# Two attention blocks of 32-token sequences: turns, norms and gate placed on other engines

### Which function is being tuned?

```python
# layer 0: 16 heads of 8
norm = maximum(norm2(x) * 128**-0.5, EPS); h = x / norm * norm_w
h = h * scale[:, None, :] + shift[:, None, :]        # scale, shift from cond
attn = where(mask == 0, -inf, q @ k.T * 8**-0.5); p = softmax(where(all_inf, 0, attn))
x = x + (p @ v) @ proj_w.T + proj_b
x = x + mlp(adaln(x))                                # silu(x1) * x2, 128 -> 2*512 -> 128
# layer 1: four attentions of 16 heads with fixed biases
nx = ln(x) * (1 + sc_m) + sh_m
o1..o4 = mha(nx, wq_m, wk_m, wv_m, wo_m, bias_m)
gate = softmax(concat(o1..o4) @ fus_wg + fus_bg)
x = x + g_m * ((gate_1*o1 + ... + gate_4*o4) @ fus_wo)
nx2 = ln(x) * (1 + sc_f) + sh_f
return x + g_f * ((silu(nx2 @ w1) * (nx2 @ w3)) @ w2)
```

### What was edited?

- The attention blocks and the attention outputs are turned by VectorE in 32x32 blocks, from SBUF to SBUF. TensorE's identity products and ScalarE's copies for them are gone. Heads and sequences lie in another order in the blocks, the values' product is one of 128 wide rows instead of sixteen small ones, and a step of the second attention is one attention (m), no longer one row group (r).
- Layer norm statistics, the modulation of z, a and f, and the four gate products move from VectorE to ScalarE; GpSimd adds the gated parts and scales the rows of the three norms.
- The count of attended keys per sequence is dropped from the mask; fully masked sequences get the same constant added on all keys.
- x1 has three buffers, x2 and x3 four. The order of all engines' calls is another one, and the `warm` products are 89 in place of 55.

```diff
-        x1 = two("x1", [P, C])
-        x2 = two("x2", [P, C])
-        x3 = two("x3", [P, C])
+        x1 = three("x1", [P, C])
+        x2 = four("x2", [P, C])
+        x3 = four("x3", [P, C])
...
-                wv = qkv[:, 2 * C:].rearrange("c (g j d) -> c g j d", g=G, j=J)
-                vw = G * HD
-                for q in range(SEQS):
-                    for j in range(J):
-                        last = mm(bank(b)[j * S:j * S + S, 2 * P + q * vw:2 * P + (q + 1) * vw],
-                                  h[:, q * S:q * S + S], wv[:, :, j, :], start=True, stop=True, skip_group_check=True)
-                last.then_inc(z_qkv_ps, 1)
+                for n in range(2):
+                    mm(bank(b)[:, n * P:n * P + P], qkv[:, n * C:n * C + C], h, start=True, stop=True)
+                mm(bank(b)[:, 2 * P:3 * P], h, qkv[:, 2 * C:], start=True, stop=True).then_inc(z_qkv_ps, 1)
...
-            def z_turn(t, b):
-                made(pe, z_exp_ok, t)
-                for g in range(G):
-                    last = pe.transpose(bank(b)[:, g * P:g * P + P], z_p[t % 2][:, g, :, :], ident)
-                last.then_inc(z_turned, 1)
...
-            def a_turn(r, t, b):
-                made(pe, a_exp_ok[r], t)
-                for m in range(M):
-                    last = pe.transpose(bank(b)[:, m * P:m * P + P], a_p[t % 2][:, r, m, :, :], ident)
-                last.then_inc(a_turned[r], 1)
...
+            def a_weigh(m, t, b):
+
+                made(pe, a_turned[m], t)
                 spread(pe, a_vs_ok, t)
-                for m in range(M):
-                    for q in range(SEQS):
-                        tok, at = slice(q * S, q * S + S), (2 * m + r % 2) * J * VW
-                        last = mm(bank(b)[tok, at:at + J * VW], a_pt[t % 2][:, r, m, tok], a_vs[t % 2][:, :, m, q, r, :],
-                                  start=True, stop=True, skip_group_check=True)
...
-            def a_to(t, b):
-                made(pe, a_o_ok[0], t)
-                made(pe, a_o_ok[1], t)
-                for m in range(M):
-                    last = pe.transpose(bank(b)[:, m * P:m * P + P], a_o[t % 2][:, m, :, :, :], ident)
-                last.then_inc(a_o_turned, 1)
...
+            def z_turn(t):
+                made(dve, z_exp_ok, t)
+                dve.transpose(z_pt[t % 2][:, :, :].rearrange("p g t -> p (g t)"), z_p[t % 2][:, :, :, :].rearrange("p r s k -> p (r s k)"))\
+                    .then_inc(z_turned, 1)
...
-            def z_xn_(t):
-                made(dve, z_rn_ok, t)
-                ts(z_xn[t % 2][:, :], x1[t % 2][:, :], z_rn[t % 2][:, 0:1], None, ALU.mult).then_inc(z_xn_ok, 1)
-
-            def a_xn_(t):
-                made(dve, a_rs_ok, t)
-                ts(a_xn[t % 2][:, :], x2[t % 2][:, :], a_mv[t % 2][:, 0:1], a_rs[t % 2][:, 0:1], ALU.subtract, ALU.mult).then_inc(a_xn_ok, 1)
-
-            def f_xn_(t):
-                made(dve, f_rs_ok, t)
-                ts(f_xn[t % 2][:, :], x3[t % 2][:, :], f_mv[t % 2][:, 0:1], f_rs[t % 2][:, 0:1], ALU.subtract, ALU.mult).then_inc(f_xn_ok, 1)
-
-            def z_mod(t, b):
-                made(dve, z_xn_turned, t)
-                modulate(bank(b)[:, 0:P], SEQS, z_xs[t % 2][:, :], z_hm[t % 2][:, :], z_xs_ok, t + 1, z_hm_ok, 0, SEQS * t)
...
-            def a_stat(t):
-                made(dve, z_x2_ok, t)
-                then(dve.bn_stats(a_st[t % 2][:, :], x2[t % 2][:, :]))
-                then(dve.bn_aggr(a_mv[t % 2][:, :], a_st[t % 2][:, :]))
-                ts(a_ve[t % 2][:, :], a_mv[t % 2][:, 1:2], LN_EPS, None, ALU.add).then_inc(a_ve_ok, 1)
...
+            def a_turn(m, t):
+                made(dve, a_exp_ok[m], t)
+                dve.transpose(a_pt[t % 2][:, m, :, :].rearrange("p g t -> p (g t)"), a_p[t % 2][:, m, :, :, :].rearrange("p g j k -> p (g j k)"))\
+                    .then_inc(a_turned[m], 1)
...
+            def a_to(t):
+                made(dve, a_o_ok[0], t)
+                made(dve, a_o_ok[1], t)
+                dve.transpose(a_ot[t % 2][:, :, :].rearrange("p m t -> p (m t)"), a_o[t % 2][:, :, :, :, :].rearrange("p m b j d -> p (m b j d)"))\
+                    .then_inc(a_ot_ok, 1)
...
-            def a_gate(t, b0, b1):
+            def a_mix(t):
                 made(dve, a_le_ok, t)
-                f, le = a_f[t % 2], a_le[t % 2]
-                for m in range(M):
-                    y = bank((b0, b1)[m // 2])[:, m % 2 * YW:m % 2 * YW + C]
-                    if m == 0:
-                        ts(f[:, 0, :], y, le[:, 0:1], None, ALU.mult).then_inc(a_f_ok, 1)
-                        dve.reciprocal(a_lr[t % 2][:, :], a_ls[t % 2][:, :]).then_inc(a_lr_ok, 1)
-                    else:
-                        dve.wait_ge(a_f_ok, M * t + m)
-                        stt(f[:, m, :], y, le[:, m:m + 1], f[:, m - 1, :], ALU.mult, ALU.add).then_inc(a_f_ok, 1)
-
-            def a_mix(t):
-                made(dve, a_lr_ok, t)
+                then(dve.reciprocal(a_lr[t % 2][:, :], a_ls[t % 2][:, :]))
+                made(dve, a_sum_ok, t)
                 dve.wait_ge(gate_ok, 16 * SEQS)
-                dve.wait_ge(a_f_ok, M * t + M)
-                then(stt(a_fg[t % 2][:, :], a_f[t % 2][:, M - 1, :], a_lr[t % 2][:, 0:1], gates[:, t, 0:C], ALU.mult, ALU.mult))
-                tt(x3[t % 2][:, :], a_fg[t % 2][:, :], x2[t % 2][:, :], ALU.add).then_inc(a_x3_ok, 1)
-
-            def f_stat(t):
-                made(dve, a_x3_ok, t)
-                then(dve.bn_stats(f_st[t % 2][:, :], x3[t % 2][:, :]))
-                then(dve.bn_aggr(f_mv[t % 2][:, :], f_st[t % 2][:, :]))
-                ts(f_ve[t % 2][:, :], f_mv[t % 2][:, 1:2], LN_EPS, None, ALU.add).then_inc(f_ve_ok, 1)
-
-            def f_mod(t, b):
-                made(dve, f_xn_turned, t)
-                modulate(bank(b)[:, 0:P], SEQS, f_xs[t % 2][:, :], f_h[t % 2][:, :], f_xs_ok, t + 1, f_h_ok, 2, SEQS * t)
+                then(stt(a_fg[t % 2][:, :], a_fs[t % 2][:, :], a_lr[t % 2][:, 0:1], gates[:, t, 0:C], ALU.mult, ALU.mult))
+                tt(x3[t % 4][:, :], a_fg[t % 2][:, :], x2[t % 4][:, :], ALU.add).then_inc(a_x3_ok, 1)
+
...
-            def z_pt_(t, b):
-                made(act, z_turned, t)
-                act.copy(z_pt[t % 2][:, :, :].rearrange("p g t -> p (g t)"), bank(b)).then_inc(z_pt_ok, 1)
-
-            def z_ot_(t, b):
-                made(act, z_o_turned, t)
-                act.copy(z_ot[t % 2][:, :], bank(b)[:, 0:P]).then_inc(z_ot_ok, 1)
...
-            def a_pt_(r, t, b):
-                made(act, a_turned[r], t)
-                act.copy(a_pt[t % 2][:, r, :, :].rearrange("p m t -> p (m t)"), bank(b)).then_inc(a_pt_ok[r], 1)
-
-            def a_ot_(t, b):
-                made(act, a_o_turned, t)
-                act.copy(a_ot[t % 2][:, :, :].rearrange("p m t -> p (m t)"), bank(b)).then_inc(a_ot_ok, 1)
...
+            def a_gate(t, b0, b1):
+
+                made(act, a_le_ok, t)
+                for m in range(M):
+                    last = act.activation(a_f[t % 2][:, m, :], bank((b0, b1)[m // 2])[:, m % 2 * YW:m % 2 * YW + C], ACT.Copy,
+                                          scale=a_le[t % 2][:, m:m + 1])
+                last.then_inc(a_f_ok, 1)
+
+            def a_stat(t):
+
+                made(act, z_x2_ok, t)
+                xn, nm = a_xn[t % 2], a_nm[t % 2]
+                act.activation(xn[:, :], x2[t % 4][:, :], ACT.Identity, scale=-1.0 / C, accum_out=nm[:, :]).then_inc(a_nm_ok, 1)
+                made(act, a_nm_ok, t)
+                act.activation(xn[:, :], x2[t % 4][:, :], ACT.Square, bias=nm[:, 0:1], accum_out=a_ss[t % 2][:, :]).then_inc(a_ss_ok, 1)
+
+            def f_stat(t):
...
+            def a_mod(t, b):
+
+                if t == 0:
+                    act.wait_ge(mod1_ok, 1)
+                made(act, a_xn_turned, t)
+                for q in range(SEQS):
+                    tok, seq = slice(q * S, q * S + S), SEQS * t + q
+                    last = act.activation(a_h[t % 2][:, tok], bank(b)[:, tok], ACT.Identity, bias=mod[:, 3, seq:seq + 1],
+                                          scale=mod[:, 2, seq:seq + 1])
+                last.then_inc(a_h_ok, 1)
+
...
+            def a_xn_(t):
+                made(pool, a_rs_ok, t)
+                ts(a_xn[t % 2][:, :], x2[t % 4][:, :], a_nm[t % 2][:, 0:1], a_rs[t % 2][:, 0:1], ALU.add, ALU.mult).then_inc(a_xn_ok, 1)
+
+            def a_sum(t):
+                made(pool, a_f_ok, t)
+                f, f2 = a_f[t % 2], a_f2[t % 2]
+                tt(out=f2[:, :, :], in0=f[:, 0:2, :], in1=f[:, 2:4, :], op=ALU.add).then_inc(a_pair_ok, 1)
+                made(pool, a_pair_ok, t)
+                tt(out=a_fs[t % 2][:, :], in0=f2[:, 0, :], in1=f2[:, 1, :], op=ALU.add).then_inc(a_sum_ok, 1)
+
...
```

More of the change, by code:

```diff
@@ L65, in three, with four @@
             return [sb(f"{name}{n}", shape, dt) for n in range(3)]
+        def four(name, shape, dt=F32):
+            return [sb(f"{name}{n}", shape, dt) for n in range(4)]
         def one(name, shape, dt=F32):
```

(338 more changed lines are left out.)

1697 lines of the change are left out of this document (650 added, 1047 removed).

### What does the profiler show before the change?

The page is one execution under the profiler, slowest core; times in us unless marked ns, Lnnn a source line. Parts: engine busy times, 40 slices in busy tenths (PEclk is TensorE's granted clock), DMA queues, the critical chain, the costliest instruction groups (busy, mean ns, idle before and its releaser), DMA issues.

```text
span 207.9 us, 9553 instructions
## 1 busy us (share of the span) xinstructions
PE 185.5 (89%) x4135; PEld 162.8 (78%) x4135; DVE 151.9 (73%) x460; ACT 117.7 (57%) x299; POOL 27.6 (13%) x52
## 2 busy tenths in 40 slices
PE   7886999899798995899979999998899899898794
PEld 7675878787687895787879799887898787797793
DVE  5556485893649769597689889895799789496953
ACT  8154389639495962088757537296581638592020
POOL 4162011021001101131000013220001120000110
PEclk9797699999999999799999999999999999999999
DMA  4993017401220000000400000202000020200000
GB/s 101 253 412 131 20 34 157 84 3 30 46 61 3 3 15 7 0 0 6 103 18 16 3 3 17 62 0 61 15 3 3 16 61 4 73 3 3 16 2 27
DMA packets 7946, 9.74 MB, mean 47 GB/s; under 512 B 1568, under 2 KB 6112, under 8 KB 7904
## 3 DMA queue, kind: packets, MB, share of 16 engines
q1 hardware_dynamic: 7904, 9.13, 16.2%
HBM read 5.62 MB, written 0.56 MB: 30 GB/s over the span
## 4 chain that ended last, share of the span: by engine, by line
PE 62%; DVE 19%; issue 9%; ACT 8%; POOL 1%; DVEq 0%; POOLq 0%
PE bank L417 16%; PE bank L477 7%; PE bank L484 6%; PE bank L493 5%; PE bank L422 4%; PE bank L460 3%; DVE a_f L1249 3%; PE bank L471 3%; PE bank L509 2%; DVE z_g L1185 2%; DVE z_act L1177 2%; PE bank L390 2%; ACT z_h L1673 2%; PE bank L305 2%; PE bank L366 1%
## 5 line engine op out<-in xcount | busy, mean ns | idle before, releaser
L1682 ACT ACTIVATE a_ks<-bank,slot 128x512 f32<-128x512 f32 x32 | 19.4, 696 | 18.1 <-PE bank L417 18.1
L1208 DVE TENSOR_REDUCE a_top<-bank 128x16 f32<-128x512 f32 x32 | 20.4, 682 | 11.6 <-PE bank L477 11.5
L1702 ACT COPY a_pt<-bank 128x512 f32<-128x512 f32 x32 | 17.8, 597 | 12.8 <-PE bank L484 12.8
L305 PE MATMUL bank<-ones 128*128 128x128 f32 x110 | 18.7, 324 | 3.4 <-DVE a_f L1249 1.3
L1213 DVE TENSOR_TENSOR a_p<-bank,a_top 128x512 f32<-128x512 f32 x32 | 20.8, 679 | 0.1
L305 PEld LDWEIGHTS bank<-ones 128*128 128x128 f32 x110 | 16.7, 232 | 4.3 <-DVE a_f L1249 1.5
L1698 ACT ACTIVATE a_p<-a_p 128x512 f32<-128x512 f32 x32 | 19.2, 649 | 0.4 <-DVE a_p L1213 0.3
L417 PE MATMUL bank<-f_h,w_ffn 128*128 128x128 f32 x128 | 17.2, 278 | 1.7 <-DVE f_h L1096 1.1
L484 PE MATMUL bank<-w_early,a_p 128*128 128x128 f32 x128 | 17.5, 276 | 1.1 <-issue 1.1
L417 PEld LDWEIGHTS bank<-f_h,w_ffn 128*128 128x128 f32 x128 | 15.4, 191 | 2.6 <-issue 2.6
L417 PE MATMUL bank<-z_hm,w_mlp 128*128 128x128 f32 x128 | 16.5, 277 | 0.8 <-DVE z_hm L1096 0.8
(11 more groups left out here) (154 smaller groups left out, 379.3 us busy)
## 6 DMA issues: line engine op xcount, KB each, us to landing
a_vs<-a_v SPq DMA_DIRECT2D x32, 72.0 KB, 2.1
gates<-gate_dram SPq DMA_DIRECT2D x4, 256.0 KB
w_mlp<-in_mlp SPq DMA_DIRECT2D x1, 772.0 KB, 9.1
w_qkv<-in_qkv SPq DMA_DIRECT2D x1, 768.0 KB, 12.0
w_ffn<-in_ffn SPq DMA_DIRECT2D x1, 768.0 KB, 13.2
w_ada<-in_ada SPq DMA_DIRECT2D x1, 717.0 KB, 10.5
z_vs<-z_v SPq DMA_DIRECT2D x32, 18.0 KB, 2.5
out_x<-x SPq DMA_DIRECT2D x8, 64.0 KB, 1.6
```

The lines of the kernel that those rows point to most:

```text
L305: mm(bank(b)[:, 0:P], ones[:, :], ones[:, :], start=True, stop=True)
L1208: dve.tensor_reduce(a_top[t % 2][:, r, :], s, AX_X, ALU.max).then_inc(a_top_ok[r], 1)
L1682: last = act.activation(a_ks[t % 2][:, s, :, :].rearrange("p m t -> p (m t)"), bank(b), ACT.Copy, scale=slot[:, s:s + 1])
L1702: act.copy(a_pt[t % 2][:, r, :, :].rearrange("p m t -> p (m t)"), bank(b)).then_inc(a_pt_ok[r], 1)
```

### How fast was the old version?

| what | us |
|---|---|
| time, median of 3 runs (lowest to highest) | 208.15 (207.95 to 209.39) |
| the profiled execution, its time and its span | 209.71 and 207.9 |
| TensorE: turns by identity, L484, L390, L501, L405 | 17.5 + 5.5 + 4.8 + 2.1 = 29.9 |
| ScalarE: copies of turned blocks, L1702, L1706, L1659, L1663 | 17.8 + 4.7 + 4.7 + 2.3 = 29.5 |
| VectorE: modulation of z, a, f, L1093 and L1096 | 4.8 + 4.6 + 4.7 = 14.1 |
| VectorE: normed rows, L1161, L1165, L1169 | 2.4 + 2.7 + 2.6 = 7.7 |
| VectorE: statistics, L1195, L1196, L1260, L1261 | 2.3 + 1.5 + 2.3 + 1.5 = 7.6 |
| VectorE: gated sum, L1245, L1249 | 2.8 + 8.4 = 11.2 |
| ScalarE, one instruction: 128x32 from PSUM (L1627) | 0.197 |
| ScalarE, one square of 128x128 and the read-out of its sum (L1667) | 0.336 + 0.220 |

### What happened to the run time?

The kernel now needs 6.6% less time.

| | before | after |
|---|---|---|
| time, median of 4 runs (lowest to highest), us | 208.05 (206.50 to 209.39) | 194.78 (193.12 to 197.10) |
| ratio, 95% interval | 1 | 0.9338 (0.9232 to 0.9444) |
| span of the profiled execution, us | 207.9 | 192.4 |
| TensorE's filler products, busy us | 18.7 | 28.1 |

The kernel is 6.6% faster. Some executions of a kernel take over 1.5% longer than its fastest, most of them at a lower granted clock; medians and ranges here hold all runs, ratios only the faster ones. The page of the kernel after: busy time of each engine, then TensorE's granted clock in 40 slices, then the chain that ended last by engine.

A forecast was written before the change was run, and what follows sets the result against it. The prediction took TensorE to bound the kernel, with about 167 us of real work. Its terms lowered the largest load to 146 us (VectorE), which at a chosen ratio of 1.3 gave 190 us, range 180 to 203.

The forecast's parts named there:

- TensorE sets the pace before, and falls to about 137 us of real work: TensorE, busy 185.5 of 207.9 us, about 167 us of it real work, loses 29.9 us of identity products.
- VectorE takes the turns at 0.68 us each and ends near 146 us: VectorE gives up 40.6 us of norms and gating, and receives 48 turns (32.6 us) and eight small ones (2.3 us).
- ScalarE ends near 137 us: ScalarE loses 29.5 us of copies and receives modulations (18.9 us), gate products (11.9 us) and sums with read-outs (17.8 us).
- GpSimd takes some 20 us more and stays idle most of the time: GpSimd receives 24 scaled rows and 16 additions at 0.456 us or more each, some 20 us.
- The ratio of the time to the largest load, 1.3 after 1.25: Largest load drops from 167 to 146 us; ratio 1.25 gives 182 us, 1.3 for three near-equal engines' waits gives 190.
- The way to the other side, ScalarE's queue holding up the norms: 96 small modulations and two-step statistics delay exponents; 1 us per 24 norms gives about 213 us; slower by over 1%: 0.07.
- Longer chains for the last tile's gate and norm, 1 to 2 us: At the last tile, norm and gate have longer chains, a cost of about 1 to 2 us.
- One hand-over fewer for each turn: Each turn goes exponent, VectorE, weighing, in place of exponent, TensorE, ScalarE, TensorE; no size given.
- More buffers let tiles run ahead: More row buffers let the next layer's tiles run further ahead; no size given.

### Why was the prediction right?

The main cause of the 13 us gain is that TensorE no longer turns the attention blocks, on an engine, VectorE, from which modulation, statistics, scaled rows and the gated sum were taken to make room. With the identity products put back into the changed kernel, and nothing else, it took 213.9 us against 194.8, and 208.8 for the kernel before beside it. With these norms and the gate back on VectorE beside the new turns it took 211.5 us. So the gain goes when either half is undone. The second half brought nothing by itself where a part of it was tried: modulation, scaled rows and buffers moved in the kernel before took 230.3 us, against 208.8. In none of these runs was the order of calls made anew for the moved work, so a part of each loss can be the order's.

- **TensorE sets the pace before, and falls to about 137 us of real work: right.** It was busy for 164.8 us, 28.1 of it filler, so 136.7. Put back, the identity products (33.2 us) raised its busy time by 25.5 us and the kernel's by 19.2. They stood between a turn and its use, so whether TensorE's load or the longer chain cost this is not told apart.
- **VectorE takes the turns at 0.68 us each and ends near 146 us: right.** A turn of 128x512 took 0.694 to 0.705 us, all 48 together 32.8 us, and VectorE was busy for 144.7 us. The Trainium skill, "VectorE: DVE Perf Modes", section "The three transpose paths", says that VectorE turns only within 32x32 blocks and leaves the result in SBUF, while TensorE's turn goes to PSUM; the trace agrees on where the result lies, as the 48 turns have no ScalarE copy behind them, and the copies' 29.5 us are gone.
- **ScalarE ends near 137 us: right in the total, wrong in a term.** The modulation of 128x32 was priced by one such instruction at 0.197 us, which has a constant scale and no bias; those of the modulation read scale and bias per partition, and 96 of them took 28.7 us, 0.299 each, not 18.9. The gate products were priced too high (11.9 us against 9.1), and the sums with their read-outs took 18.1 us for 17.8. With these the parts add up to 144.1 us, and the engine was busy for 137.9: the forecast added times of groups to an engine's busy time, in which neighbouring instructions that overlap count once. That the total came out is luck.
- **GpSimd takes some 20 us more and stays idle most of the time: right.** It rose by 23.3 us, to 50.9 of 192.4. Scaling the rows there has little or no part in the gain: with the three norms' rows scaled on VectorE again the kernel took 193.2 us in its one run at a granted clock of 0.998, and 196.8 to 199.8 in three at 0.966 to 0.983. The changed kernel took 193.1 to 195.4 at 0.996 to 1.0, and 197.1 at 0.983.
- **The ratio of the time to the largest load, 1.3 after 1.25: the mis-sized step.** Time over largest load is 194.8/144.7, or 1.35, and that is most of the 4.8 us between the forecast of 190 and the measurement; about 2 us of it are the time outside the span (194.1 against 192.4 us in the profiled execution), which the forecast left out. A ratio is no mechanism, and that a chosen one came so near is in part luck. The step also took the fullest engine, VectorE, for the one that sets the time; but the chain that ended last in the changed kernel is 55% TensorE's, 22% ScalarE's and 11% VectorE's. What the runs show is that two engines share the limit now: more work for TensorE alone (25.5 us of busy time) cost 19.2 us, more for VectorE (33.0 us, from 144.7 to 177.7, taken off ScalarE and GpSimd) cost 16.7. In the first case TensorE's share of the chain was 67%, in the second VectorE's was 50%. The Trainium skill, "Perfetto Trace Analysis", section "Optimizing Scalar/DVE Operations", says that work of a saturated VectorE may be worth moving to ScalarE or even GpSimd. By that rule the trace agrees, with a limit: with the modulation alone back, at a VectorE load of 155 us, the cost was 1.5 us and is not told from none; all parts at 178 us cost 16.7.
- **The way to the other side, ScalarE's queue holding up the norms: not in the changed kernel, but real in the old one.** The forecast had a loss to about 213 us if each of 24 norms were held up by 1 us (190 and 24 make 214). With the modulation back on VectorE the changed kernel took 196.3 us, no less than the 194.8, so the 96 small instructions in ScalarE's queue cost it nothing that shows. In the kernel before, where ScalarE still copied turned blocks, modulation, scaled rows and buffers moved cost 21 us, and VectorE waited 14.3 us for the squares and 14.2 for a tanh on ScalarE, against 1.2 and 0.9. The order of that kernel was not made anew, so the 21 us are not the queue's alone.
- **Longer chains for the last tile's gate and norm, 1 to 2 us: right in kind, too small.** From the last tile's maximum of the gate's logits to its row block after the attention it is 2.7 us before and 4.8 after, and from there to its last addition 9.2 and 9.8 us: 2.7 us longer in all.
- **One hand-over fewer for each turn: right in kind.** The copy is gone from the chain; what a hand-over is worth was not measured by itself.
- **More buffers let tiles run ahead: seen, not measured.** The last row block that enters the second layer was written at 136.4 us, not 167.7, and follows the release of a buffer four tiles back, not two. This is not enough for the gain: with the identity products put back it was written at 146.7 us, with norms and gate back on VectorE at 147.9, and these kernels took 213.9 and 211.5 us. Nor did four buffers in the old order, beside moved modulation and scaled rows, bring any gain. An order that uses two buffers, with turns on VectorE, wasn't tried; how much of the 13 us needs the buffers and the new order stays open.
- **A steadier clock was not named, and is not the cause.** The mean granted clock went from 0.967 to 0.996. With 12 more filler products early in the kernel before, the stretch at 0.52 went to 1.00 and the time stayed (208.9 against 208.8 us); two of its runs at a mean of 0.997 and 1.0 took 206.5 and 207.6 us. At a like clock the gain stands: the changed kernel took 197.1 us at 0.983, the kernel before 205.4 to 210.0 at 0.982 to 0.984. About 2 us of the 13 at most are the clock's.

### What carries over to other kernels?

When work moves from the fullest engine to the next, ask what must leave the next one first: here the turns on VectorE were worth 13 us together with the norms that left it, and nothing or less without that, in the orders that were tried. Such a run needs its own order of calls before its loss is taken for the price of the half that is missing. Price a run with both halves apart before crediting one. A part that costs little when it is undone alone can still be needed with its neighbours: here the parts cost 9 us at most one by one and 16.7 together.

### What did the runs show of the hardware that was not expected?

- ScalarE took as long for a 128x32 block from PSUM with scale and bias from SBUF as for a 128x128 one: 9.5 to 9.7 us for 32 of the former, 9.1 to 9.4 for 32 of the latter, which have one scale or bias per partition. The 0.197 us of a lone 128x32 with a constant scale was no guide.
- GpSimd's scaling of a row block of 128x128 by one factor took 0.608 to 0.669 us, with an addition and a factor 0.445 to 0.459 us, and with a subtraction and a factor 0.796 to 0.860 us (in the two runs where the mean was subtracted). Why the forms differ was not followed up; adding a negated mean, as the changed kernel does, took about half as long.
- VectorE's 32x32 turn of 128x512 float32 (0.695 us) costs about the same as a subtraction of that size (0.671 us).
